# An audio tower in fp32 on one core: feed-forward part computed transposed, offsets moved to ScalarE, expert tables packed, all instruction orders written anew

## Chip, cores and metric

One core of one Trainium2 chip. The metric is the device time of one execution in microseconds (us); lower is better. All arithmetic is float32.

## What is computed

The reference, cut to what matters (x is 64 clips x 750 rows x 256):

```python
# tokenizer: 47 blocks of 16 rows a clip
w     = softmax(blocks @ w_proj_w + b)              # weights of the 16 rows
wmean = sum(w * blocks); wvar = sum(w * (blocks - wmean)**2)
stats = concat(wmean, sqrt(wvar + 1e-8), blocks.max(axis=2))
h     = layernorm(stats @ s_proj_w + s_proj_b) * ln_g + ln_b + pos_emb
# attention: a gated recurrence along the 47 tokens
q, k, v = projections of layernorm(h)               # 8 heads of 64
attn  = softmax over the heads of (q . k) / 8
state = decay * state + (1 - decay) * attn * v      # token after token
h     = h + layernorm((q * state + sigmoid(q * aug)) @ Wo + bo)
# feed-forward
z     = layernorm(h)
shared = (silu(z @ sw1.T) * (z @ sw3.T)) @ sw2.T    # every token
# router: softmax(z @ w_gate.T), 2 of 4 groups, 2 of 8 experts a token; the routed
# rows are scattered by expert number, so they land in the first 8 output rows only
out   = h + shared; out[0, 0:8] += routed
```

## The kernel before, in words

**Tiles.** A tile is two consecutive tokens (blocks) of all 64 clips, 128 partitions; there are 24 tiles (`TILES`). Each tile is loaded twice: as token rows `xt` (one partition a token, 2 MB) for the logits and the maximum, and as block rows `xx` (32 blocks x 4 parts, 2 MB in four DMAs) for the weighted sums, with the squares beside it.

**Stages of a tile.** VectorE makes 16 row products in four parts (`dots`, line 1541: one input in PSUM) and a tree of maxima (`maxima8`, L1552, and `maxima1`, L1556 to L1561: all in SBUF). ScalarE takes the exponentials (`exp_logits`, L744); SyncE brings them from one layout to the other (`place_weights`, four 2 KB DMAs, L426); GpSimd spreads them into a block matrix (`spread_weights`, L543); TensorE forms weighted sums of rows and squares in four column strips (`weighted_sums`, L1143, 16 matmuls of 512 columns). Then follow transposes into `stats`, the projection (`project_stats`, L1168), the normalisation, query, key and value (L1185), the state recurrence split between VectorE (`even_state`, `odd_state`) and GpSimd (`carry_state` L535, `decay_state` L568), the output projection (`project_out`, L1221) and the feed-forward part.

**Normalisation.** GpSimd computes the mean pieces (`mean_of`), the reciprocal deviation by a power (`rstd_of`, L499 and L501) and, for the normalisations 1 and 3, an offset (`offset_of`, L513), all on 128x1; ScalarE then applies scale and offset (`norm`, L787).

**Feed-forward part.** `z` is transposed (L1228) and copied to `zT`. `ffn_up1` (L1234) has the stationary operand `zT` and streams gate and sw1 together, 264 columns; `ffn_up3` (L1240) streams sw3, 256 columns; the tokens come out on the partitions. After `silu_a` and `silu_b` the product `g2` is transposed (`transpose_g`, L1247, into the bank `turned`, which the transposes of the maxima and of `a_in` use too), copied by ScalarE (`evacuate_g`, L854) and multiplied by sw2 (`ffn_down`, L1253). `result` (L1659) adds and SyncE stores.

In the trace each fp32 matmul is two records (a pair of weight load and matmul each), and each transpose is one.

**Routing, at the end.** The router works in two batches (18 tiles early, 6 late) in many short VectorE steps. `table` (L1269) multiplies the first eight token rows by the expert weights, eight columns of weights and 512 streamed, in four passes into three banks; `table_rows` (L864) copies each, `load_tables` rearranges them by four DMAs. `count_chosen` (L1277, L1279) adds up the chosen experts, and six groups of four tiles are transposed (L1286), looked up (L1296) and accumulated (L1307).

**Order.** Every engine has its own order, written out by hand: a start for tiles 0 to 5, a loop (`periods`) of 8 passes, each of two tiles, and an end from tile 20 on. In the body of the loop `at(n)` is the tile n places behind the newest. Semaphores count each stage; `done(engine, stage, tile, lag)` waits for a stage of the tile `lag` before. An engine takes its instructions strictly in that order, so what stands behind a waiting one waits too; this holds for SyncE's DMAs as well. VectorE and GpSimd run beside each other throughout.

```python
            def offset_of(i, tile):
                rstd_of(i, tile)
                done(pool, f"nm{i}", tile)
                done(pool, f"rstd{i}", tile)
                pool.tensor_tensor(offset[i][:], neg_mean[i][:], rstd[i][:], ALU.mult).then_inc(S[f"off{i}"], 1)
```

Of the kernel before, what the change touches and what calls it, by code (L numbers as in the profile page):

```python
# [28 lines left out]
P = 128  # L29
# [64 lines left out]
def audio_tower(nc, a, out):  # L94
    x = a["x"]
    with ExitStack() as ctx:
# [86 lines left out]
        half_tanh, g2, gT = sb("half_tanh", P, D), sb("g2", P, D), sb("gT", P, 2, P)  # L183
# [6 lines left out]
        def carve(name, *shape):  # L190
# [19 lines left out]
        tab_rows = carve("tab_rows", E, 2, E * HID)  # L210
# [34 lines left out]
            ffned3 ffned1 gated htanh g1ed g2ed gTed gTevac downed h3ed""".split()  # L245
        names += "pairwed pairw2ed pairTed pairTevac looked rtanhed acced".split()
        tabbed, tab_rowed = [sem(f"tabbed{b}") for b in range(4)], [sem(f"tab_rowed{b}") for b in range(4)]
# [19 lines left out]
        def at_tile(n):  # L267

            return tile_of(0, n)
# [43 lines left out]
        def _(sp):  # L313
# [81 lines left out]
            def load_tables():  # L395

                for b in range(4):
                    sp.wait_ge(tab_rowed[b], 1)
                done(sp, "summed", at_tile(TILES - 1))
                for s in range(2):  # L400
                    for kind in range(2):
                        sp.dma_start(tab[s * PAIRS:(s + 1) * PAIRS, kind, :],
                                     tab_rows[:, kind, :].rearrange("e (g n) -> e g n", g=E)).then_inc(tab_in, 16)
# [27 lines left out]
            load_sproj()  # L431
            load_rows()
            load_block_rows(at_tile(0))
            load_wide()
            load_late_rows()
            place_weights(at_tile(0))
            load_mats()
            load_token_rows(at_tile(2))
# [3 lines left out]
            load_pos(at_tile(1))  # L442
            load_token_rows(at_tile(3))
            load_block_rows(at_tile(2))
            place_weights(at_tile(2))
            load_pos(at_tile(2))
            load_token_rows(at_tile(4))
            load_block_rows(at_tile(3))
            load_pos(at_tile(3))
            place_weights(at_tile(3))  # L450
            load_block_rows(at_tile(4))
# [3 lines left out]
            load_pos(at_tile(5))  # L455

            with sp.Fori(LAGS // 2, TILES // 2 - 1) as h:
                for c in range(2):
                    at = lambda lag: tile_of(h, c - lag)
                    load_token_rows(at(0))  # L460
                    load_block_rows(at(1))
                    place_weights(at(1))
                    load_pos(at(0))
                    store(at(6))
            load_block_rows(at_tile(21))
            load_token_rows(at_tile(22))
            place_weights(at_tile(21))
            load_last_token_rows(at_tile(23))
            load_pos(at_tile(22))
            store(at_tile(16))  # L470
            load_pos(at_tile(23))
            load_block_rows(at_tile(22))
            store(at_tile(17))
            place_weights(at_tile(22))
            load_experts()
            store(at_tile(18))
            load_last_block_rows(at_tile(23))
            load_first8()
            place_weights(at_tile(23))
            store(at_tile(19))  # L480
            store(at_tile(20))
            store(at_tile(21))
            load_w2()
            store(at_tile(22))
            load_tables()
# [9 lines left out]
        def _(pool):  # L495
# [12 lines left out]

            def offset_of(i, tile):
                rstd_of(i, tile)  # L510
                done(pool, f"nm{i}", tile)
                done(pool, f"rstd{i}", tile)
                pool.tensor_tensor(offset[i][:], neg_mean[i][:], rstd[i][:], ALU.mult).then_inc(S[f"off{i}"], 1)  # L513
# [75 lines left out]
            def table_operands():  # L589

                pool.wait_ge(tab_in, 64)
# [23 lines left out]
            means_of_wo()  # L615
# [3 lines left out]
            spread_weights(at_tile(1))  # L619
            mean_of(1, at_tile(0))  # L620
            add_pos(at_tile(1))
            offset_of(1, at_tile(0))
            spread_weights(at_tile(2))
            residual_bias(at_tile(0))
            rstd_of(0, at_tile(1))
            mean_of(1, at_tile(1))
            mean_of_bo()
            carry_state(at_tile(0))
            offset_of(1, at_tile(1))
            decay_state(at_tile(0))  # L630
            add_aug(at_tile(0))
            rstd_of(2, at_tile(0))
            add_pos(at_tile(2))
# [499 lines left out]
        def _(pe):  # L1133
# [13 lines left out]
            def transpose_maxima(tile):  # L1147
                done(pe, "maxed1", tile)
                done(pe, "gTevac", tile, 4)
                if isinstance(tile[0], int):  # L1150
                    done(pe, "aTevac", tile, 2)
# [945 lines left out]
```

## Time and profile before

| what | value |
|---|---|
| median of 3 runs | 577.99 us (576.18 to 578.15) |
| profiled execution, own time | 578.04 us |
| its span, first to last instruction | 576.0 us |
| TensorE matmul busy | 505.0 us (88%), 2542 records |
| VectorE busy | 480.3 us (83%) |
| ScalarE busy | 396.2 us (69%) |
| GpSimd busy | 294.3 us (51%) |
| mean granted clock of TensorE | 0.985 |
| DMA | 115.62 MB, mean 201 GB/s |

The names in the profile are PE for TensorE (PEld its weight loads, which run beside the matmuls), DVE for VectorE, ACT for ScalarE, POOL for GpSimd, SP for SyncE. Busy times are unions, so an instruction whose tail lies under the next one counts once. A row of the chain tells what the end of the kernel hung on at that time. Tile names of the drain are often `xx`, since its small tensors lie in those buffers.

### The profile page before, as it was taken

To read this page: it belongs to the slowest core of one execution; us is meant where nothing else is said; L and a number is where in the kernel's file an instruction comes from. 1 tells how busy PE (TensorE), PEld (TensorE's weight loads), DVE (VectorE), ACT (ScalarE), POOL (GpSimd) and SP (SyncE) were. 2 spreads that over 40 slices of the span, in tenths; PEclk is the share of its full clock that TensorE was granted. 3 is DMA by queue.
4 is the path that set the end of the run, shared out by engine and by line. 5 is a ranking of instruction groups with operands and counts; after the bars stand their busy time and mean duration, and the time that the engine had idled before them with its cause. 6 is when DMAs were issued, how large, how long until landed. Compare 5 with 4: busy or idle time off the path is not lost.

```text
span 576.0 us, 9709 instructions
## 1 busy us (share of the span) xinstructions
PE 505.0 (88%) x2542; PEld 293.7 (51%) x2542; DVE 480.3 (83%) x1430; ACT 396.2 (69%) x919; POOL 294.3 (51%) x503
## 2 busy tenths in 40 slices
PE   0079879999999999999999999999999898998497
PEld 0024445466556655555565556555565664553384
DVE  5939988999999999999999999999989898743631
ACT  0267788788878887878787878788877787643021
POOL 0015255656665666566756665666846455442211
PEclk9999999999999999999999999999999999999589
DMA  8999899947977797779778978797792970011000
GB/s 300 299 370 297 238 252 270 275 177 172 275 244 215 193 277 233 219 187 281 228 201 208 284 224 203 215 278 234 171 310 108 293 170 10 1 27 74 14 2 1
DMA packets 39785, 115.62 MB, mean 201 GB/s; under 512 B 16833, under 2 KB 23313, under 8 KB 36369
## 3 DMA queue, kind: packets, MB, share of 16 engines
q1 hardware_dynamic: 39618, 115.23, 69.1%
q10 hardware_dynamic: 144, 0.13, 0.4%
q8 instruction: 9, 0.15, 0.1%
q14 instruction: 14, 0.11, 0.1%
HBM read 111.93 MB, written 3.09 MB: 200 GB/s over the span
## 4 chain that ended last, share of the span: by engine, by line
PE 35%; DVE 21%; DMA 14%; issue 11%; POOL 9%; ACT 6%; SPq 3%; DVEq 0%; POOLq 0%; ACTq 0%
DVE product L1541 9%; PE psum L1185 9%; DMA xt<-in_x 8%; PE psum L1143 6%; DMA pos<-in_L_tok_pos_emb 4%; PE psum L1221 4%; PE psum L1168 3%; POOL offset L513 3%; PE psum L1296 2%; POOL rstd L501 2%; PE psum L1253 2%; DVE max L1558 2%; DVE max L1556 2%; DMA xx<-in_x 2%; PE psum L1234 2%
## 5 line engine op out<-in xcount | busy, mean ns | idle before, releaser
L1541 DVE CUSTOM_DVE_ANT_0 product<-xt,psum,wproj_row 128x256 f32<-128x256 f32 x384 | 161.3, 475 | 5.4 <-DMA xt<-in_x 2.8
L1185 PE MATMUL psum<-mats,aT 128*128 128x512 f32 x288 | 136.2, 595 | 1.2 <-DVE state L1624 0.6
L740 ACT ACTIVATE xx<-xx 128x4096 f32<-128x4096 f32 x24 | 86.6, 3606 | 9.2 <-DMA xx<-in_x 9.1
L1143 PE MATMUL psum<-xx,spread 128*32 128x512 f32 x768 | 90.2, 611 | 3.0 <-issue 1.6
L1168 PE MATMUL psum<-mats,stats 128*128 128x256 f32 x288 | 68.2, 386 | 8.2 <-ACT stats L767 8.1
L1185 PEld LDWEIGHTS psum<-mats,aT 128*128 128x128 f32 x288 | 50.9, 190 | 40.1 <-issue 36.8
L1168 PEld LDWEIGHTS psum<-mats,stats 128*128 128x128 f32 x288 | 52.9, 190 | 24.0 <-ACT stats L767 16.3
L568 POOL TENSOR_TENSOR decayed<-state,decay 128x256 f32<-128x256 f32 x24 | 32.3, 1348 | 54.8 <-DVE state L1619 54.8
L501 POOL TENSOR_TENSOR rstd<-ve,const 128x1 f32<-128x1 f32 x96 | 52.7, 549 | 7.5
L1143 PEld LDWEIGHTS psum<-xx,spread 128*32 128x32 f32 x768 | 23.5, 112 | 64.0 <-issue 62.1
L1552 DVE TENSOR_TENSOR max<-xt 128x2048 f32<-128x2048 f32 x24 | 55.8, 2324 | 0.2 <-DMA xt<-in_x 0.2
L559 POOL TENSOR_TENSOR late<-late 128x512 f32<-128x512 f32 x24 | 33.6, 1400 | 36.3 <-DVE late L1630 36.3
L1221 PE MATMUL psum<-mats,late 128*128 128x256 f32 x192 | 47.5, 390 | 1.6 <-POOL late L559 1.6
L543 POOL TENSOR_TENSOR spread<-weight,const 128x512 f32<-128x512 f32 x24 | 26.4, 1099 | 43.4 <-DMA weight<-expo 43.4
L499 POOL TENSOR_TENSOR ve<-var,const 128x1 f32<-128x1 f32 x96 | 18.8, 196 | 54.8 <-ACT squared L793 26.9
L1221 PEld LDWEIGHTS psum<-mats,late 128*128 128x128 f32 x192 | 34.6, 189 | 21.8 <-POOL late L559 17.0
L513 POOL TENSOR_TENSOR offset<-neg_mean,rstd 128x1 f32<-128x1 f32 x48 | 40.6, 846 | 6.9
L1153 PE MATMUL psum<-const,max 128*128 128x128 f32 x48 | 10.5, 301 | 32.0 <-DMA const<-in_const 30.7
L802 ACT ACTIVATE squared<-h,mean_part 128x256 f32<-128x256 f32 x48 | 24.1, 503 | 13.3 <-POOL mean_part L506 13.3
L767 ACT ACT_TABLE_LOAD x24 | 30.8, 1283 | 0.5
L1541 DVE DVE_READ_ACCUMULATOR2_ANT logit<- 128x1 f32 x384 | 31.1, 81 | 0.0
L1556 DVE TENSOR_TENSOR max<-max 128x1024 f32<-128x1024 f32 x24 | 29.8, 1243 | 0.0
(182 smaller groups left out, 1021.6 us busy)
## 6 DMA issues: line engine op xcount, KB each, us to landing
xx<-in_x SPq DMA_DIRECT2D x92, 512.0 KB, 12.4
xt<-in_x SPq DMA_DIRECT2D x22, 2048.0 KB, 9.3
pos<-in_L_tok_pos_emb SPq DMA_DIRECT2D x24, 128.0 KB, 2.9
tower_out<-h SPq DMA_DIRECT2D x23, 128.0 KB, 2.5
mats<-in_mats SPq DMA_DIRECT2D x1, 2828.0 KB, 16.9
xt<-in_x SPq DMA_DIRECT2D x4, 512.0 KB, 7.7
xt<-in_experts SPq DMA_DIRECT2D x1, 2048.0 KB, 8.9
weight<-expo SPq DMA_DIRECT2D x96, 2.0 KB, 8.1
```

What stands on the lines that cost most here:

```text
L501: pool.tensor_tensor(rstd[i][:], ve[i][:], minus_half, ALU.pow).then_inc(S[f"rstd{i}"], 1)
L513: pool.tensor_tensor(offset[i][:], neg_mean[i][:], rstd[i][:], ALU.mult).then_inc(S[f"off{i}"], 1)
L559: pool.tensor_tensor(oT[tile[1]], qs, aug, ALU.add).then_inc(S["oTed"], 1)
L568: pool.tensor_tensor(decayed[:], state[tile[1]][:, :, 0:P:2], decay[:], ALU.mult).then_inc(S["decayedd"], 1)
L740: act.activation(xx[p][:, 1, :], xx[p][:, 0, :], ACT.Square).then_inc(S["squared"], 1)
L1143: last = pe.matmul(bank[0][s * BL:(s + 1) * BL, :], spread[:, s, j, :], xx[p][:, :, col:col + D], start=(j == 0), stop=(j == JR - 1), tile ...
L1168: last = pe.matmul(token_p[:, 0:D], stats[p][:, c, :], sproj[:, c, :], start=False, stop=(c == 5), skip_group_check=True)
L1185: last = pe.matmul(to, aT[:, c, :], w[:, c, :], start=(c == 0), stop=(c == 1))
L1221: last = pe.matmul(out_p[:, 0:D], oT[p][:, c, :], wo[:, c, :], start=False, stop=(c == NC - 1), skip_group_check=True)
L1541: last = dve.tensor_tensor_reduce(out=product[:, j, :], in0=xt[p][:, c * D:(c + 1) * D], in1=wproj_p[:, 0:D], scale=1.0, scalar=wproj_b, o ...
L1552: dve.tensor_tensor(max8[:], xt[p][:, 0:half], xt[p][:, half:], ALU.max).then_inc(S["maxed8"], 1)
L1556: dve.tensor_tensor(max8[:, 0:4 * D], max8[:, 0:4 * D], max8[:, 4 * D:8 * D], ALU.max).then_inc(S["maxed4"], 1)
```

## The change

The feed-forward products swap their operands, so that the hidden units come out on the partitions, and `transpose_g`, `evacuate_g` and `gT` go. `offset_of` goes from GpSimd; `norm` on ScalarE computes the offset itself. The four table passes become one group in four column strips of bank 0, with a table in halves of 64 columns, and eight DMAs rearrange it. `keep_running` issues products of the state tile with itself that nothing reads: 12 at the start after the first exponentials, 3, 6 and 2 in the drain. All orders are written anew.

```diff
-            def offset_of(i, tile):
...
             def norm(i, dst, src, tile, name):
 
+                done(act, f"nm{i}", tile)
+                done(act, f"rstd{i}", tile)
+                act.activation(offset[i][:], neg_mean[i][:], ACT.Copy, scale=rstd[i][:, 0:1]).then_inc(S[f"off{i}"], 1)
                 done(act, f"off{i}", tile)
...
             def ffn_up1(tile):
                 done(pe, "zTevac", tile)
+                for m in range(2):
+                    for c in range(2):
+                        pe.matmul(bank[6][:, m * P:(m + 1) * P], gate_up1[:, c, E + m * P:E + (m + 1) * P], zT[:, c, :],
+                                  start=(m == 0 and c == 0), stop=(c == 1), skip_group_check=True)
                 for c in range(2):
-                    last = pe.matmul(bank[6][:, 0:E + D], zT[:, c, :], gate_up1[:, c, :], start=(c == 0), stop=(c == 1))
+                    last = pe.matmul(bank[6][:, D:D + E], zT[:, c, :], gate_up1[:, c, 0:E], start=False, stop=(c == 1), skip_group_check=True)
...
             def ffn_up3(tile):
+                for m in range(2):
+                    for c in range(2):
+                        last = pe.matmul(bank[7][:, m * P:(m + 1) * P], up3[:, c, m * P:(m + 1) * P], zT[:, c, :], start=(c == 0), stop=(c == 1))
...
             def ffn_down(tile):
-                done(pe, "gTevac", tile)
+                done(pe, "g2ed", tile)
                 for c in range(2):
-                    last = pe.matmul(bank[7][:, 0:D], gT[:, c, :], down[:, c, :], start=(c == 0), stop=(c == 1))
+                    last = pe.matmul(bank[7][:, 0:D], g2[:, c * P:(c + 1) * P], down[:, c, :], start=(c == 0), stop=(c == 1))
...
+            def tables():
+                pe.wait_ge(experts_in, 16)
+                done(pe, "reluedv", at_tile(TILES - 1))
                 for c in range(2):
+                    for b in range(4):
+                        w = (w1, w3)[b // 2]
+                        last = pe.matmul(bank[0][b * BL:b * BL + E, :], z_first[:, c, 0:E], w[:, c, :, (b % 2) * HID // 2:(b % 2 + 1) * HID // 2],
+                                         start=(c == 0), stop=(c == 1), tile_position=(0, b * BL))
...
             def count_chosen():
...
                 pe.matmul(bank[3][:, 0:E], ones, mine[:], start=True, stop=False)
+                done(pe, "qsed", at_tile(TILES - 1))
+                keep_running(6)
                 pe.wait_ge(route, COUNT_READY)
...
+            def keep_running(n):
+                for _ in range(n):
+                    pe.matmul(qvu[:, :], state[1][:, 0, :], state[1][:].rearrange("p c n -> p (c n)"), start=True, stop=True)
...
+            pe.wait_ge(state_zero, 1)
+            done(pe, "exped", at_tile(0))
+            keep_running(12)
             pe.wait_ge(const_in, 16)
```

In the drain TensorE's end now reads `ffn_up3(23)`, `keep_running(3)`, `count_chosen()`, `ffn_down(23)`, `keep_running(2)`, then the pairs. The new loop bodies, in the order of each engine (the number is the place behind the newest tile):

```
TensorE  transpose_z 6, transpose_u 5, transpose_maxima 2, transpose_q 5, ffn_up1 6, transpose_a 4, ffn_up3 6, query 4,
         transpose_stats 2, project_out 5, key 4, project_stats 2, ffn_down 6, value 4, weighted_sums 1
VectorE  even_state 5, dots(part 3) 1, odd_state 5, logit_max 1, query_state 5, token_scale 3, silu_a 6, variance 2,
         invert_sum 1, silu_b 6, maxima8 1, maxima1 1, dots(0) 0, attention_scale 5, residual 5, key_query 4, token_out 3,
         scores 4, dots(1) 0, head_sum 4, result 6, weigh_value 4, dots(2) 0
ScalarE  evacuate_z 6, evacuate_maxima 2, augment_tanh 5, evacuate_a 4, gate_and_tanh 6, mean_and_square 2, exp_logits 1,
         seed_out 5, seed_token 2, evacuate_q 4, evacuate_stats 2, square_out 5, squares 1, square_h2 5, square_token 2,
         square_h1 3, exp_scores 4, ffn_in 5, attention_in 3
GpSimd   decay_state 5, residual_bias 5, rstd(0) 3, add_aug 5, rstd(2) 5, spread_weights 1, mean(3) 5, mean(1) 3,
         rstd(3) 5, rstd(1) 3, carry_state 4, add_pos 2
SyncE    load_token_rows 0, place_weights 1, load_block_rows 0, store 6, load_pos 1
```

Before, the bodies had these: TensorE `weighted_sums 2` fifth after `key 4`; GpSimd `spread_weights 2` third; ScalarE `exp_logits 1`, `exp_scores 4` one after the other; VectorE `maxima8 1` after `scores 4` and `maxima1 1` between `even_state 4` and `odd_state 4`; SyncE `load_token_rows 0, load_block_rows 1, place_weights 1, load_pos 0, store 6`. At the start SyncE now issues the block rows of tile 0, then `place_weights(0)`, then the constants, the rows, the token rows of tile 2 and the matrices; before, the constants came before `place_weights(0)` and the matrices before those token rows. At the end `load_experts` moves from before `store(18)` to after `store(20)`, and `load_tables` from after `store(22)` to before `store(21)`.

## Rows read from the trace of the kernel before

**Rows 1.** Windows: us, then PE, PEld, DVE, ACT, POOL busy, clock, DMA share, GB/s.

```profile
140.91:179.76 38.85, 37.31 (x193) 21.99 (x193) 36.76 (x113) 31.08 (x72) 24.72 (x40) 1.00 0.79 230
...
0.00:115.00 115.00, 76.08 (x361) 37.45 (x362) 91.33 (x277) 71.10 (x157) 39.69 (x72) 1.00 0.97 288
413.00:500.00 87.00, 81.37 (x406) 47.67 (x405) 75.72 (x215) 63.77 (x152) 45.97 (x90) 1.00 0.56 158
...
545.00:550.00 5.00, 4.67 (x15) 3.83 (x16) 3.27 (x6) 0.00 (x0) 0.00 (x0) 0.50 0.04 13
```

**Rows 2.** Chain of waits, one pass of the loop: start us, us, what.

```profile
183.62 1.72 PE psum L1185 x4
185.34 3.57 PE psum L1143 x32
189.28 0.86 PE psum L1253 x4
190.14 0.44 PE psum L1207 x4
...
208.19 2.06 POOL offset L513
```

**Rows 3.** Timeline beside the long offset; then three lines' durations (min/median/max).

```profile
188.53 2.28 DVE L1552 TENSOR_TENSOR max<-xt 128x2048 f32<-128x2048 f32 x1
188.81 2.06 POOL L513 TENSOR_TENSOR offset<-neg_mean,rstd 128x1 f32<-128x1 f32 x1
...
L1558 DVE TENSOR_TENSOR max<-max x24: 691/1111/1636, 20.9 to 475.2; 128x512 f32<-128x512 f32 x24
...
L1561 DVE TENSOR_TENSOR max<-max x24: 424/832/1281, 21.7 to 476.6; 128x256 f32<-128x256 f32 x24
...
L513 POOL TENSOR_TENSOR offset<-neg_mean,rstd x48: 189/190/2057, 58.8 to 525.9; 128x1 f32<-128x1 f32 x48
```

**Rows 4.** Timeline of two kinds of weight load; a small ScalarE copy's group.

```profile
569.26 0.30 PEld L1520 LDWEIGHTS psum<-const,xx 128*128 128x128 f32 x2 [0.97 <-DVE xx L2048]
...
189.00 0.73 PEld L1253 LDWEIGHTS psum<-mats,gT 128*128 128x128 f32 x4
...
L843 ACT ACTIVATE z_first<-psum 128x4 f32 x16 | 3.1, 194 | 0.0
```

**Rows 5.** Timeline of the start: weighted sums of tile 0, and what waits.

```profile
33.45 6.48 PE L1143 MATMUL psum<-xx,spread 128*32 128x512 f32 x32 [1.25 <-ACT xx L740]
...
40.86 0.48 DVE L1573 SCALAR_TENSOR_TENSOR mean_var<-psum,inv_sum,mean_sq 128x256 f32<-128x256 f32 x1 [8.13 <-ACT mean_sq L750]
```

**Rows 6.** Tile weight: DMA landing times; SyncE's issues in one tile of the loop.

```profile
DMA to landing us min/median/max: 2.3/8.1/14.7
...
181.77 3.20 SPq L332 DMA_DIRECT2D xx<-in_x  x4
188.58 2.54 SPq L426 DMA_DIRECT2D weight<-expo  x4
```

**Rows 7.** Chain of waits: a late token load, then pieces of the drain.

```profile
416.09 13.78 DMA xt<-in_x
...
518.34 1.81 PE psum L1269 x4
...
536.45 0.33 DVE xx L1747
...
541.61 0.39 ACT gT L854
542.05 2.09 PE psum L1253 x4
...
545.33 1.94 PE psum L1286 x8
547.27 3.71 PE psum L1296 x8
...
551.59 1.73 PE psum L1296 x8
```

More of the change, by code:

```diff
@@ L1238, in ffn_up3 @@
                 done(pe, "zfirst", tile)
-                for c in range(2):
-                    last = pe.matmul(bank[7][:, 0:D], zT[:, c, :], up3[:, c, :], start=(c == 0), stop=(c == 1))
-                last.then_inc(S["ffned3"], 1)
-            def transpose_g(tile):
-                done(pe, "g2ed", tile)
-                done(pe, "aTevac", tile, -2)
-                for c in range(2):
-                    last = pe.transpose(turned[:, c * P:(c + 1) * P], g2[:, c * P:(c + 1) * P], ident)
-                last.then_inc(S["gTed"], 1)
@@ new lines, in _ @@
+            project_out(at_tile(0))
+            transpose_stats(at_tile(3))
+            query(at_tile(1))
+            key(at_tile(1))
+            project_stats(at_tile(3))
+            value(at_tile(1))
+            weighted_sums(at_tile(4))
+            def period(at):
+                transpose_z(at(6))
+                transpose_u(at(5))
+                transpose_maxima(at(2))
+                transpose_q(at(5))
+                ffn_up1(at(6))
+                transpose_a(at(4))
+                ffn_up3(at(6))
@@ L1468, in _ @@
-            key(at_tile(21))
+            value(at_tile(21))
             weighted_sums(at_tile(23))
+            transpose_u(at_tile(21))
             transpose_z(at_tile(20))
-            value(at_tile(21))
+            transpose_a(at_tile(22))
+            transpose_q(at_tile(21))
+            ffn_up1(at_tile(20))
+            query(at_tile(22))
             transpose_stats(at_tile(23))
-            ffn_up1(at_tile(20))
-            transpose_q(at_tile(21))
-            transpose_a(at_tile(22))
@@ L1501, in _ @@
             ffn_up1(at_tile(22))
-            table(0)
+            tables()
             project_out(at_tile(23))
             ffn_up3(at_tile(22))
-            transpose_g(at_tile(22))
-            table(2)
             ffn_down(at_tile(22))
@@ L1904, in _ @@
             periods(dve, period)
+            token_scale(at_tile(19))
+            variance(at_tile(20))
+            even_state(at_tile(17))
+            dots(at_tile(21), 3)
+            odd_state(at_tile(17))
+            logit_max(at_tile(21))
             silu_a(at_tile(16))
             query_state(at_tile(17))
-            invert_sum(at_tile(20))
             silu_b(at_tile(16))
             maxima8(at_tile(21))
-            dots(at_tile(21), 1)
+            maxima1(at_tile(21))
+            token_out(at_tile(19))
@@ L1920, in _ @@
-            result(at_tile(16))
-            logit_max(at_tile(21))
-            variance(at_tile(20))
             weigh_value(at_tile(18))
-            maxima1(at_tile(21))
+            dots(at_tile(22), 1)
             even_state(at_tile(18))
-            invert_sum(at_tile(21))
-            dots(at_tile(22), 0)
+            dots(at_tile(22), 2)
+            variance(at_tile(21))
             odd_state(at_tile(18))
+            dots(at_tile(22), 3)
+            token_scale(at_tile(20))
+            query_state(at_tile(18))
```

798 lines of the change are left out of this document (370 added, 428 removed).

## The prediction

> **What bounds the kernel now.** I read the windows first. One pass of the loop is two tiles; all eight passes take 38.85 us, with TensorE busy 37.3 of it, VectorE 36.8, ScalarE 31.1 and GpSimd 24.7, and the DMA engines 0.79 [rows 1]. So two engines are nearly full and neither quite. Up to 115 us the DMA engines are 0.97 busy; from 413 to 500 us TensorE still has 81.4 of 87.0 us; and in the drain the granted clock falls to 0.50 of 2.4 GHz, the 1.2 GHz level [rows 1]. Next the chain of waits through a pass [rows 2]: it runs down TensorE, crosses to VectorE and comes back over GpSimd and ScalarE. Its largest piece outside the two full engines is one offset of GpSimd, 2.06 us. The timeline shows why [rows 3]: that 128x1 multiply starts 0.28 us after VectorE's 128x2048 maximum and ends when the maximum ends. Elsewhere the same instruction takes 0.19 us. VectorE pays as well: the 128x512 and 128x256 maxima take 0.69 and 0.42 us at their shortest and 1.11 and 0.83 us at the median, while GpSimd's decay and position adds run beside them.
>
> The Trainium skill (SBUF — State Buffer, Who interferes with whom) says that a VectorE instruction with two SBUF inputs contends with a GpSimd instruction that reads SBUF. The trace agrees, with 2.06 us against 0.19; by a full block until the first has ended, as its Summary has it, the same sum comes out.
>
> **TensorE's floor.** A floor is the pitch of the pieces in the chain [rows 2]. Four 512-column records take 1.72 us, 0.43 each, so query, key and value are 5.16 us a tile; the weighted sums 3.57; twelve 256-column records at 0.215 (0.86 for four) 2.58 for the projection; eight of them 1.72 for the output projection; twenty transpose records at 0.11 (0.44 for four) 2.20; the FFN 0.89 (0.86 x 264/256) + 0.86 + 0.86. Sum 17.8 us a tile, 35.7 a pass, of 38.85. VectorE's floor is its busy time less 2 x (0.42 + 0.41) of stretched maxima: 35.1.
>
> **The transposed FFN.** Two transpose records go: -0.22 us a tile. The first product was four 264-column records (0.89); it becomes eight of 128 columns and four of 8, each with a 128x128 load. Two such loads span 0.30 us at 0.19 each, so a load's pitch is 0.11 [rows 4], the same as the array time of 128 columns (half of 0.215). A load does run under the matmul before it: four loads take 0.73 us beside matmuls at a 0.215 pitch [rows 4]. So the first product costs 12 x 0.11 = 1.32, +0.43; the second 8 x 0.11 = 0.88, +0.02. Net +0.23 us a tile: floor 18.1, 36.2 a pass. What goes on the other side is a hop: the ScalarE copy of 0.39 us [rows 7] and its hand-offs, off the path except in the drain. Bounds for the pitch: 0.11, and 0.22 if load and matmul followed one another. I take 0.11, since the load and the 256-column rows both show overlap, though no row has both at 128.
>
> **Offsets on ScalarE.** 48 GpSimd multiplies become 48 activations of 128x1. The nearest row is the 128x4 copy, 0.194 us [rows 4]; bounds 0.08 and 0.28. Where GpSimd needed 0.19 us unhindered the path is even; where it needed 2.06, 1.87 us go from the chain of each pass. ScalarE gets about 0.4 us a pair against 0.39 x 2 taken away, and 31.1 of 38.85 busy covers it; without that cover it would be at most 0.8 us a pass.
>
> **The new loop order.** I walked it with these pieces. From the first transpose, even_state starts near 1 us, the last dots end near 3, query_state near 4; add_aug runs until 5.6 just before the big maximum, and GpSimd then waits for its next square. So the maxima at 5.6 to 10 meet almost no GpSimd reads: 0.83 us of VectorE a tile comes back. The late waits are close to one another (output projection wanted at 5.9, its operand there at 5.7; the scores' exponential near the reciprocal at 15.9), so some hand-offs will remain. Chain arithmetic gives 38.85 - 1.87 - 0.42 + 0.3 = 36.9; the floor is 36.2; the offset alone would give 37.0. I take 37.1, about 0.9 over the floor: 8 x 1.75 = **-14.0 us**. Bounds: 36.3 (-20) and 38.5 (-3).
>
> **The start.** The weighted sums of tile 0 run at the 1.2 GHz level, 6.48 us, and VectorE stands 8.13 us for what follows [rows 5]. Twelve unread products (24 records of 512 columns) now run while the constants load, so the sums should take 3.6: -2.9. The constants are queued ahead of the rows, but behind the placing of tile 0's weights, which waits for its exponentials. The same bytes have to come, with the DMA engines 0.97 full, so little more can be had: **-2.5**, bounds -6 and +3. The products cost nothing as long as they end before the constants and the squares are in; wholly at the low level they would take 24 x 0.86 = 20.6 us and push the sums back, which is the +3.
>
> **413 to 500 us.** The same lifting of contention for some four tiles (3.3 us of VectorE), and token rows that took 13.78 us on the chain [rows 7] and are now issued earlier against the block rows: **-3**, bounds -8 and +2, as TensorE has only 5.6 us idle there.
>
> **The drain.** Four passes over the expert tables cost 1.81 us each one after another [rows 7], three of them in the chain of the last two tiles; side by side in four column strips they cost one: -3.6. At the low clock the down projection takes 2.09 us against 0.86, the first transposes 1.94 against 0.9, the first look-ups 3.71 against 1.73 [rows 7]: -4.2 if the unread products keep the clock. The last tile's transposes and copy go: -1.2. Price of the products: three and six at 0.86 after up3 end near 538.3, while the count's operand is ready at 536.8 [rows 7] and 0.8 of that gap lies under the weights' steps: +0.7; the last two, 1.72, against a result and pair step of 1.3: +0.4. Gate records +0.2. Sum **-7.7**, bounds -10 and -2. Eight table DMAs for four cost SyncE 2.4 us more, covered by some 10 us until the pairs want them; the expert load now waits for store 20 and has some 18 us of cover. Both would fall on the drain if late.
>
> **The sum.** -14.0 - 2.5 - 3 - 7.7 = -27.2. The profiled execution took 578.04 us (576.0 span and 2.04 around it), the median is 577.99, so both give **551 us**. A measurement of this kernel tells about 0.5% (2.9 us) from no change.
>
> **The rivals.** *Weight loads bind TensorE (0.09).* If twenty 128-column pairs a tile go at 0.16 instead of 0.11, the floor is 19.1, a pass 39 us, the loop gives nothing: 578 + 1 - 13.2 = 566. Against it: the overlap in rows 4; for it: the two pitches are equal, so nothing is spare. The Trainium skill (TensorE: Matmul & The Clock Gate, Back-to-back issue gap) gives 81 ns a pair at 128 columns where the array alone would take 56, a factor of 1.45; an estimate by it is that same 0.16, and no row of before has such a pair.
>
> *Placing decides the period, and it gets slower (0.10).* The exponentials, the placing by four DMAs, the spreading and the weighted sums, which had two periods, now stand in one. Exponentials end near 5.3 us; the last DMA is issued near 7.2. The median landing of these is 8.1 us, the shortest 2.3 [rows 6]. With 8.1 the spread ends at 16.5 and the sums at 20.2 us, against 19.4 now: +0.77 x 16 = +12.3, start and tail give nothing, the drain -7.7: 583. For it: the median. Against it: the placing was issued behind token rows and then 2 MB of block rows, which four DMAs issue just ahead [rows 6]; the new order puts only the 2 MB of token rows ahead, some 6 us earlier, and the block rows behind, so I expect landing near 10.5 and 2 us of slack. The point is a landing of 6 us; past 8 it costs more than everything else brings.
>
> *The contention moves (0.12).* Spreading or another GpSimd read falls under the maxima after all, a pass stays at 38.4: 562. *The loop reaches its floor (0.12):* 36.3 a pass, 544.
>
> **How the numbers follow.** The forecast has 0.57, its own range 544 to 559. All cases but placing are faster; with the edges of the bounds I give faster 0.87, same 0.04, slower 0.09. The range 540 to 571 leaves out the slower rival and the far ends.
>
> **What would show it.** A pass of 36.4 to 37.9 us; no GpSimd or maximum row stretched beside the other (offset gone from GpSimd, 128x512 maximum near 0.69); FFN records at 0.11 pitch; weight DMAs landing well before the sums; clock 1.00 to the end; one 1.8 us table group. A pass over 38.5 us with spread waiting on the DMA, or FFN pairs at 0.16 and up, would make it wrong.

## The result, and the profile of the changed kernel

The changed kernel takes 559.03 us (median of four runs, 556.74 to 561.03); the kernel before took 577.78 in the same comparison. The ratio is 0.967, interval 0.9644 to 0.9698: 18.8 us faster, where 27.2 were forecast. The profiled execution is the longest of the four, 561.03 us with a span of 558.2.

The page of the changed kernel: engine rows, chain by engine, and a DMA row (KB each, us to landing).

```profile
PE 511.5 (92%) x2828; PEld 320.1 (57%) x2828; DVE 467.5 (84%) x1430; ACT 405.7 (73%) x943; POOL 235.9 (42%) x455
...
PE 70%; DMA 8%; ACT 6%; DVE 6%; issue 5%; POOL 2%; SPq 2%; DVEq 0%; POOLq 0%; ACTq 0%
...
weight<-expo SPq DMA_DIRECT2D x96, 2.0 KB, 3.3
```

The chain is TensorE for 70% of the span. L1310 in the lines below stands for the 46 records of the 23 unread products. The transfers that place the weights land 3.3 us after their issue at the median, where it was 8.1 [rows 6].

Windows of the changed kernel: one pass of the loop, then the run cut at VectorE's reductions of the logits of tiles 5, 20 and 23 (columns as in rows 1).

```profile
177.73:214.14 36.41, 36.41 (x213) 23.50 (x213) 35.47 (x115) 31.90 (x74) 18.52 (x36) 1.00 0.87 245
...
0.00:108.20 108.20, 77.83 (x366) 39.12 (x366) 82.23 (x260) 67.09 (x143) 26.99 (x53) 0.97 1.00 297
108.20:381.10 272.90, 272.72 (x1587) 175.77 (x1587) 265.50 (x842) 238.83 (x553) 138.29 (x271) 1.00 0.86 242
381.10:452.90 71.80, 69.03 (x382) 44.63 (x381) 66.50 (x190) 58.51 (x143) 38.12 (x71) 1.00 0.72 200
452.90:558.20 105.30, 91.95 (x499) 60.59 (x497) 53.25 (x143) 41.27 (x107) 32.45 (x62) 0.95 0.09 29
```

The same cuts in the kernel before:

```profile
0.00:109.90 109.90, 71.33 (x338) 35.25 (x342) 87.06 (x270) 67.40 (x145) 35.32 (x65) 1.00 0.96 291
109.90:401.30 291.40, 279.88 (x1445) 164.96 (x1440) 275.77 (x842) 233.16 (x542) 185.43 (x300) 1.00 0.80 227
401.30:467.30 66.00, 62.73 (x330) 38.02 (x322) 58.33 (x179) 51.60 (x128) 38.26 (x69) 1.00 0.80 225
467.30:576.00 108.70, 91.01 (x440) 55.50 (x438) 59.17 (x145) 44.02 (x110) 35.27 (x70) 0.92 0.10 24
```

Read the first column of the two against each other: start -1.7, fifteen tiles of the loop -18.5, the three tiles behind it **+5.8**, the rest -3.4, together -17.8, the difference of the spans. The loop gave more than forecast and TensorE is busy 272.72 of 272.90 us: it is a bound (the run with half of the FFN's depth, below, shows a second one as near). The stretch behind the loop lost, and there TensorE does 69.03 us of work where it did 62.73.

Each of these figures is from one execution. The traces of the experiments below give the scatter. The first cut lies at 105.6 to 109.1 us with the new start and at 108.5 to 109.9 with the old, so the -1.7 is not firm. The three tiles behind the loop take 66.0, 66.9 and 69.0 us in the three kernels in the old order, and 71.3 to 72.6 in the new order, but for two runs whose loop was slowed (75.7 and 78.4). The loss there is real, and some 3 to 6 us.

Part of it is a distance. Before, VectorE started the result of tile 0 3.5 us after the logits' reduction of tile 5 (113.4 and 109.9), and now it starts it 13.3 us after (121.5 and 108.2). Of the 9.8 us, 3.5 are a longer way of each tile from its reduction to its result (101.1 us in the loop before, 104.6 now); the rest comes with the shorter pass itself, as five tiles now take some 6 us less. So at either cut more late work is still to be done. TensorE's records show which (query, key and value in the first stretch, then in the third, each before and after):

```profile
L1185 PE MATMUL psum<-mats,aT 128*128 128x512 f32 x32 | 15.4, 605 | 0.9 <-ACT aT L819 0.5 <-DVE state L1624 0.3
L1170 PE MATMUL psum<-mats,aT 128*128 128x512 f32 x24 | 11.2, 597 | 0.0
...
L1185 PE MATMUL psum<-mats,aT 128*128 128x512 f32 x40 | 19.0, 597 | 0.3 <-DVE state L1624 0.3
L1170 PE MATMUL psum<-mats,aT 128*128 128x512 f32 x48 | 22.7, 596 | 0.2 <-DVE state L1602 0.2
```

Eight records fewer stand ahead of the first cut and eight more behind the loop, and eight of the output projection likewise (16 and 8, then 24 and 32): some 5.2 us of TensorE's work that is left over when the loop ends. Another 2.6 us of that stretch are only the cut: one more projection of a tile (48 records for 36) falls ahead of the reduction of tile 23, and 12 fewer behind it. Smaller differences go the other way.

One pass of the loop, chain of waits of the changed kernel (start us, us, what):

```profile
179.12 0.89 PE psum L1221 x8
180.02 0.35 PE psum L1224 x4
...
180.63 0.89 PE psum L1231 x8
```

The chain never leaves TensorE in the pass. L1221 and L1231 are the transposed FFN products: eight records of 128 columns, each with its own 128x128 load, in 0.89 us, 0.11 each; the four of 8 columns (L1224) take 0.35, 0.09 each, where 0.11 was reckoned. That is far above what 8 columns need by the pitch of the others, so there something else than the columns is the limit.

Timeline of the same pass around the large maximum:

```profile
183.05 2.29 DVE L1530 TENSOR_TENSOR max<-xt 128x2048 f32<-128x2048 f32 x1
185.37 1.23 DVE L1534 TENSOR_TENSOR max<-max 128x1024 f32<-128x1024 f32 x1
186.63 0.69 DVE L1536 TENSOR_TENSOR max<-max 128x512 f32<-128x512 f32 x1
186.69 0.68 POOL L499 TENSOR_TENSOR ve<-var,const 128x1 f32<-128x1 f32 x1 [3.57 <-ACT squared L794]
187.36 0.42 DVE L1539 TENSOR_TENSOR max<-max 128x256 f32<-128x256 f32 x1
```

GpSimd stands idle for 3.57 us, waiting for ScalarE's square, and under that gap lie the two large maxima. All four maxima run at their shortest (0.69 and 0.42 for the small ones, against medians of 1.11 and 0.83 [rows 3]). A GpSimd step of 128x1 still takes 0.68 us beside the 128x512 maximum.

The drain of the changed kernel, chain of waits:

```profile
499.00 1.88 PE psum L1247 x16
...
500.90 0.59 ACT xx L858
...
511.19 1.91 PE psum L1231 x8
513.10 2.60 PE psum L1310 x6
...
515.83 5.25 PE psum L1310 x12
...
524.57 2.07 PE psum L1237 x4
526.64 3.41 PE psum L1310 x4
...
531.36 1.99 PE psum L1276 x8
```

VectorE at the count, from the timeline:

```profile
521.30 0.17 DVE L1730 COPY xx<-psum 128x8 f32<-128x8 f32 x1 [2.17 <-PE psum L1259]
```

One table group of 1.88 us stands where three of 1.81 were on the chain, but four copies of its result (L858, 0.59 us each) now stand on it too. The products are on the chain themselves: the count's VectorE copy waits 2.17 us for its matmul, and the last two products (3.41 us) hold back the transposes of the pairs. The down projection before them takes 2.07 us all the same, at the 1.2 GHz level: the clock was granted at 0.50 from 525 to 530 us. The first look-ups do come down, from 3.71 us to 1.99. From the last gate to the end it is 47.0 us, where it was 46.5.

This is one execution, and the clock falls elsewhere in others. `exp1_early` (below) has the same drain instructions; its chain:

```profile
515.48 5.25 PE psum L1310 x12
...
524.23 1.13 PE psum L1237 x4
525.36 1.72 PE psum L1310 x4
```

The pause ahead of the down projection is the same (3.4 us), but here the clock is granted at 1.00 from 520 to 530 us, the down projection takes 1.13 us, the last two products 1.72, the pairs' copy on VectorE waits 0.53 us for them and not 2.31, and from the last gate to the end it is 44.1 us. So the same instructions differ by 2.9 us here, and no single trace prices the products.

### The profile page after: what moved, and what is told of

Its sections match the earlier page's. It is cut to its first block, busy times and chain, and to the rows that moved or that the text cites. A ratio compares the mean times of both kernels' runs of the same rounds, so it can differ in the third digit from the quotient of the medians.

```text
span 558.2 us, 10263 instructions
## 1 busy us (share of the span) xinstructions
PE 511.5 (92%) x2828; PEld 320.1 (57%) x2828; DVE 467.5 (84%) x1430; ACT 405.7 (73%) x943; POOL 235.9 (42%) x455
## 4 chain that ended last, share of the span: by engine, by line
PE 70%; DMA 8%; ACT 6%; DVE 6%; issue 5%; POOL 2%; SPq 2%; DVEq 0%; POOLq 0%; ACTq 0%
PE psum L1170 17%; PE psum L1126 12%; PE psum L1151 9%; DMA xx<-in_x 7%; PE psum L1206 6%; PE psum L1221 4%; PE psum L1237 3%; PE psum L1231 3%; PE psum L1310 2%; PE psum L1276 2%; PE psum L1198 2%; PE psum L1142 2%; PE psum L1192 1%; PE psum L1213 1%; PE psum L1224 1%
## 5 line engine op out<-in xcount | busy, mean ns | idle before, releaser
L734 ACT ACTIVATE xx<-xx 128x4096 f32<-128x4096 f32 x24 | 86.6, 3609 | 13.1 <-DMA xx<-in_x 13.1
L1126 PE MATMUL psum<-xx,spread 128*32 128x512 f32 x768 | 87.4, 595 | 4.4 <-POOL spread L537 3.5
L1170 PEld LDWEIGHTS psum<-mats,aT 128*128 128x128 f32 x288 | 52.2, 190 | 38.8 <-issue 35.8
L1151 PEld LDWEIGHTS psum<-mats,stats 128*128 128x128 f32 x288 | 55.7, 195 | 21.4 <-issue 9.3
L499 POOL TENSOR_TENSOR ve<-var,const 128x1 f32<-128x1 f32 x96 | 28.2, 294 | 86.6 <-ACT squared L794 77.3
L501 POOL TENSOR_TENSOR rstd<-ve,const 128x1 f32<-128x1 f32 x96 | 58.2, 606 | 7.5
L1206 PE MATMUL psum<-mats,late 128*128 128x256 f32 x192 | 45.7, 381 | 0.6 <-POOL late L553 0.6
L1310 PE MATMUL psum<-state 128*128 128x512 f32 x46 | 24.4, 687 | 17.3 <-ACT expo L738 17.3
L562 POOL TENSOR_TENSOR decayed<-state,decay 128x256 f32<-128x256 f32 x24 | 17.8, 743 | 49.6 <-DVE state L1597 49.6
L553 POOL TENSOR_TENSOR late<-late 128x512 f32<-128x512 f32 x24 | 30.6, 1275 | 18.3 <-DVE late L1608 18.3
L1237 PE MATMUL psum<-mats,g 128*128 128x256 f32 x96 | 25.9, 394 | 4.5 <-DVE g L1630 4.5
```

The costliest lines, as they stand in the source:

```text
L501: pool.tensor_tensor(rstd[i][:], ve[i][:], minus_half, ALU.pow).then_inc(S[f"rstd{i}"], 1)
L553: pool.tensor_tensor(oT[tile[1]], qs, aug, ALU.add).then_inc(S["oTed"], 1)
L734: act.activation(xx[p][:, 1, :], xx[p][:, 0, :], ACT.Square).then_inc(S["squared"], 1)
L1126: last = pe.matmul(bank[0][s * BL:(s + 1) * BL, :], spread[:, s, j, :], xx[p][:, :, col:col + D], start=(j == 0), stop=(j == JR - 1), tile ...
L1151: last = pe.matmul(token_p[:, 0:D], stats[p][:, c, :], sproj[:, c, :], start=False, stop=(c == 5), skip_group_check=True)
L1170: last = pe.matmul(to, aT[:, c, :], w[:, c, :], start=(c == 0), stop=(c == 1))
```

## The experiments

Each comparison with the kernel before was made on the same chip. Three theories stood after the result: (A) the loop's gain is GpSimd's contention with VectorE lifted, by the offset or by the order; (B) it is the balance of the waits by the new order; (C) the products cost what they save.

**Without the unread products.**

```diff
-                keep_running(6)
...
-            keep_running(12)
...
-            keep_running(3)
...
-            keep_running(2)
```

> The changed kernel without any of the 23 unread products. My forecast had them bring 4.2 us of clock in the drain against 1.1 us of price, and 2.9 us at the start: by that theory this is 5 to 6 us slower than the changed kernel. The trace of the changed kernel says otherwise: VectorE waits 2.2 us for the count behind the six, the transposes of the pairs wait 2.3 us behind the last two, and only 2.8 us of look-ups and transposes come back; by it this is 0 to 3 us faster. The loop stays at 36.4 us a pass by both.

Measured: 558.07 us, ratio 0.965 (0.9621 to 0.9678), not told apart from the kernel with them (0.967). Its drain, chain of waits:

```profile
523.59 2.09 PE psum L1237 x4
...
528.81 2.50 PE psum L1275 x8
```

Down projection 2.09 us (2.07 with the products), transposes (1.94) and part of the first look-ups at the low level, and yet the first look-ups end at 531.31 us, with the products at 533.35. This alone is within the 2.9 us by which two executions of one drain differ. The runs say more: beside the next kernel, which keeps the eleven products of the drain, on the same chip and with six executions each, this one is 2.9 us shorter (558.07, 556.29 to 559.07, against 560.98, 557.12 to 561.72). So the products bring nothing, and those of the drain probably cost 2 to 3 us.

**Without the twelve at the start alone.**

```diff
-            keep_running(12)
```

> The changed kernel without the twelve unread products at the start, those of the drain kept. If the start is bound by its DMAs, the weighted sums of tile 0 go back to some 6.5 us, but nothing of it reaches the loop: within 1.5 us of the changed kernel. If the products carry the start: 3 us slower.

Measured: 560.98 us, 0.9699 (0.9665 to 0.9732), not told apart from the changed kernel. The weighted sums of tile 0 take 6.55 us instead of 3.64, but the projection behind them 4.22 instead of 4.75. Windows of this kernel, over the sums and over the projection, and the twelve products at the start of the changed kernel (24 records, min/median/max in ns):

```profile
31.00:38.00 7.00, 6.55 (x32) 1.57 (x32) 2.08 (x11) 3.31 (x17) 0.21 (x1) 1.00 1.02 433
...
44.00:49.00 5.00, 4.50 (x14) 3.58 (x15) 2.65 (x13) 4.97 (x14) 0.67 (x2) 0.67 0.98 234
...
L1310 PE MATMUL psum<-state x24: 592/592/1190, 17.3 to 29.3; 128*128 128x512 f32 x24
```

The long sums stand in a window whose granted clock reads 1.00, and so do the first products (17.3 to 20 us), though they take 1190 ns where the later ones take 592. From 17.3 to 19.9 us three of them fill 2.58 us, 0.86 each; that is the pitch of the same records at a granted 0.50 in the drain (four in 3.41 us), and double the 0.43 that follows. The column reads 1.00 in the changed kernel also from 10 to 15 us, when TensorE had done nothing. So at the start it can't be used, and the durations, which are nearly double, put the sums at the 1.2 GHz level, as the prediction had them. The products do nearly halve the time of the sums, but no gain of it is seen behind them.

**Offsets on GpSimd again**, in the new order.

```diff
+            def offset_of(i, tile):
+                rstd_of(i, tile)
...
+                pool.tensor_tensor(offset[i][:], neg_mean[i][:], rstd[i][:], ALU.mult).then_inc(S[f"off{i}"], 1)
...
-                act.activation(offset[i][:], neg_mean[i][:], ACT.Copy, scale=rstd[i][:, 0:1]).then_inc(S[f"off{i}"], 1)
```

> The changed kernel with the 48 offsets back on GpSimd (0.19 us each), the new order kept. If the order is what takes the small GpSimd instructions out from under the maxima, a pass stays at 36.4 to 36.7 us and the time within 3 us. If moving the offsets to ScalarE is what removed the 1.87 us of each pass, a pass returns to 38 us or more: 13 us slower or more.

Measured: 562.32 us, 0.9723 (0.969 to 0.9755). A pass takes 36.41 us as in the changed kernel. The loop's gain does not need the move. The result of tile 23 is 3.3 us later (530.0 for 526.7), but 0.9 of it is there at the first cut already (109.1 for 108.2), before the loop; what the move gives lies outside the loop and near the edge of what can be told.

**Offsets on ScalarE in the old order**, the other side of it.

```diff
-                pool.tensor_tensor(offset[i][:], neg_mean[i][:], rstd[i][:], ALU.mult).then_inc(S[f"off{i}"], 1)
...
+                act.activation(offset[i][:], neg_mean[i][:], ACT.Copy, scale=rstd[i][:, 0:1]).then_inc(S[f"off{i}"], 1)
```

> The kernel before, its own order, with the 48 offsets computed by ScalarE. The chain of the old loop holds one offset of 2.06 us under the big maximum in each pass. If that is a real link, 1.9 us less 0.1 go from each pass: 37.1 us, 14 us faster than before. If the reciprocal deviation behind it (0.2 and 0.55 us, the same engine) falls under the same maximum instead, or another stage is as late, 0 to 5 us.

Measured: 578.06 us, 1.0009 (0.9988 to 1.003): nothing. Its chain of waits and its timeline at the place where the offset was:

```profile
207.11 2.20 POOL ve L499
```

```profile
206.98 2.28 DVE L1549 TENSOR_TENSOR max<-xt 128x2048 f32<-128x2048 f32 x1
207.08 2.23 POOL L499 TENSOR_TENSOR ve<-var,const 128x1 f32<-128x1 f32 x1
```

The next GpSimd instruction takes the blocked one's place: a 128x1 step that elsewhere takes 0.19 us takes 2.23 under the maximum, and the pass keeps its 38.85 us. The blocked time belongs to whatever GpSimd reads under the maximum, and not to the instruction that happened to stand there.

**The transposed FFN alone**, in the old order.

```diff
-                act.activation(gate[:, bass.ds(t, 1), :].rearrange("p a e -> p (a e)"), bank[6][:, 0:E], ACT.Copy).then_inc(S["gated"], 1)
...
-            def transpose_g(tile):
...
+                for m in range(2):
+                    for c in range(2):
+                        pe.matmul(bank[6][:, m * P:(m + 1) * P], gate_up1[:, c, E + m * P:E + (m + 1) * P], zT[:, c, :],
+                                  start=(m == 0 and c == 0), stop=(c == 1), skip_group_check=True)
```

> The kernel before, its own order, with the feed-forward part transposed and nothing else. TensorE gets 0.2 to 0.25 us more a tile by the sum of pitches (+0.5 a pass on 37.3 busy), and one transpose with its ScalarE copy goes. If the loop of before hangs on its chain, which runs on TensorE for half a pass: 0 to +4 us. If the missing hop is worth more: up to 5 us faster.

Measured: 574.84 us, 0.9958 (0.9935 to 0.9981), 2.5 us faster; a pass takes 38.5 us. It does not slow the loop, and its hop removed is worth little alone.

**Half of the FFN's depth.** The first and third FFN products are made over one of the two halves of the depth, the other products as they are (the gate's product is whole). TensorE has eight records of 0.11 us less a tile.

```diff
-                    for c in range(2):
+                    for c in range(1):
```

> The changed kernel with half of the depth of the first and third feed-forward product left out (eight of sixteen 128-column records a tile, 0.88 us; the result is not the reference's). If TensorE alone bounds the loop, a pass falls from 36.4 to 34.7 us. If VectorE (35.5 busy) is just behind, it stops at 35.5 to 36.0.

Measured: one run, 556.24 us. A window in the loop, a little shorter than a pass, and the chain there:

```profile
177.70:213.50 35.80, 34.69 (x194) 21.30 (x193) 34.86 (x111) 31.44 (x74) 18.12 (x36) 1.00 0.86 246
```

```profile
192.97 0.40 ACT e_score L824 x2
193.85 0.37 DVE u L1588
```

Over the 7.5 passes between the cuts (107.7 and 379.7 us) a pass is 36.3 us, against 36.4: with TensorE relieved of 1.8 us, only 0.1 comes off. The chain then runs on VectorE, with a wait for the exponential of the scores. So VectorE's path, idle time and all, is as long as TensorE's: the loop stands on both.

**Maxima behind the scores**, as in the old order.

```diff
-                maxima8(at(1))
-                maxima1(at(1))
...
+                maxima8(at(1))
+                maxima1(at(1))
```

> The changed kernel with one thing of the loop's old order put back: VectorE's maxima stand behind the scores, where GpSimd's small steps of the normalisations follow at once, instead of ahead of them. If the gain of the loop is that those steps no longer fall under the maxima, they stretch again (a 128x1 row of 2 us or more in each tile) and a pass goes from 36.4 to 38 us or more: 12 us slower or more. If the gain is a better balance of the whole order, a pass stays under 37.2.

Measured: 616.54 us, 1.0681 (1.0654 to 1.0707). Its chain of waits:

```profile
211.32 8.63 DMA xt<-in_x
```

This leaves open the question that it was made for. The token buffer comes free later, its load is issued later, and VectorE waits for the rows: a pass takes 43.3 us. GpSimd's steps are stretched again (L499 up to 2.17 us), but what that costs can't be taken out of it.

**One GpSimd read under the maximum**, and nothing else moved on any other engine.

```diff
                 add_aug(at(5))
+                carry_state(at(4))
                 rstd_of(2, at(5))
...
-                carry_state(at(4))
```

> The changed kernel with one GpSimd instruction of the loop (the carried state, 0.75 us, wanted only in the next period) moved to where GpSimd now waits while VectorE's maxima run; nothing else moves. If a GpSimd read and the maxima shut each other out, the carry takes some 2 us there and one maximum is held up by part of 0.75 us. If VectorE's own time (35.5 of 36.4 us a pass) leaves that much room, the pass stays within 0.3 us and the kernel within 3 us; if VectorE is as tight as TensorE, a pass gets up to 1.5 us longer and the kernel up to 12 us slower. Without contention: carry 0.75 us, nothing moves.

Measured: 564.89 us, 0.979 (0.9771 to 0.981). Timeline:

```profile
182.31 2.29 DVE L1530 TENSOR_TENSOR max<-xt 128x2048 f32<-128x2048 f32 x1
182.34 2.85 POOL L529 TENSOR_TENSOR carried<-state,decay 128x256 f32<-128x256 f32 x1
184.63 1.65 DVE L1534 TENSOR_TENSOR max<-max 128x1024 f32<-128x1024 f32 x1
...
200.77 0.75 POOL L529 TENSOR_TENSOR carried<-state,decay 128x256 f32<-128x256 f32 x1
200.82 2.84 DVE L1530 TENSOR_TENSOR max<-xt 128x2048 f32<-128x2048 f32 x1
```

It meets the maximum in both tiles of a pass. In one it starts 0.03 us after the maximum: GpSimd's multiply takes 2.85 us for 0.75, and VectorE's next maximum 1.65 for 1.23. In the other it starts 0.05 us ahead, keeps its 0.75, and the maximum takes 2.84 for 2.29. So whichever starts second waits, and VectorE pays in both, 0.42 and 0.55 us. The pass grows from 36.4 to 37.2 us, 0.8 x 8 = 6.4 us, about what it lost by the medians (5.9), and no more than VectorE's 0.97. This is theory A by itself, at one place.

**Block rows issued ahead of the weights' placing**, the slower rival made real.

```diff
+                    load_block_rows(at(0))
                     place_weights(at(1))
-                    load_block_rows(at(0))
```

> The changed kernel with the block rows issued ahead of the placing in the loop, as before the change. This is the slower rival made on purpose: the weights land behind 4 MB. By the hand walk there are some 2 us of slack and landing goes from about 3 us to 8 or more, so a pass grows to 37.5 to 41 us and the kernel is 9 to 35 us slower than the changed one. If the placing has much slack, nothing moves.

Measured: 667.11 us, 1.1535 (1.1493 to 1.1576). A wait from 180 to 290 us (us in total, times, longest), the placing's landing time, and the chain at one tile:

```profile
POOL spread L537 <- DMA weight<-expo: 31.8, 4, 8.5
```

```profile
DMA to landing us min/median/max: 1.8/11.2/13.2
...
185.08 11.43 DMA weight<-expo
...
197.68 5.29 PE psum L1126 x32
```

Landing goes from 3.3 to 11.2 us, and a tile takes 25.0 us instead of 18.2. The mechanism of the rival is there. Its price of 0.77 us a tile was for a landing of 8.1 us, which no run in the new order has; with the 3.1 us more of landing the same sum gives 3.9, and 6.8 were measured. Some 1.7 of the difference is the clock, which the rival left out: the weighted sums take 5.29 us for 3.57, at a granted clock of 0.68 from 197.6 to 203 us, behind the wait for the placing.

**Fewer products in the drain** (three instead of six right ahead of the late count, none after the last down projection).

```diff
-                keep_running(6)
+                keep_running(3)
...
-            keep_running(2)
```

> The changed kernel with three unread products ahead of the late count instead of six and none after the last down projection. VectorE no longer waits 2.2 us for the count, the pairs' transposes no longer wait 2.3 us; the clock may be lower for the first look-ups, at most 2.8 us. So 1.5 to 4.5 us faster than the changed kernel; 0 to 1 if the clock falls as it does without any.

Measured: 558.79 us, 0.9664 (0.9629 to 0.9699): no difference to be told.

**The same, with the four table copies behind the last tile's gate.**

```diff
-            table_rows()
...
+            table_rows()
```

> Three unread products ahead of the late count, none after the last down projection, and the four copies of the expert tables (0.6 us each) behind the last tile's gates instead of ahead of its squares. The copies stand in the chain of the changed kernel for 2.4 us, so this takes 2 to 4 us off drain_33 if nothing else is as late; 0 to 1 us if the table's way to the look-ups then ends last.

Measured: 557.45 us, 0.9652 (0.9634 to 0.967), the shortest of all, 20.3 us under before; but its interval overlaps with the changed kernel's. Its chain:

```profile
521.40 1.14 PE psum L1237 x4
...
526.18 3.48 PE psum L1276 x8
```

From the reduction of tile 23 to its gate it is 58.9 us, with the copies ahead of the gate 58.8 (`drain_33`): TensorE's output projection and third FFN product fill the place of the copies on the chain, so their 2.4 us were no cost of their own. Here the down projection is quick (1.14 us, granted clock 1.00 from 515 to 520 us) and the look-ups are slow instead (3.48 us, clock 0.57 from 525 to 530): the low level comes at another place.

**Exponentials of tile 1 earlier at the start.**

```diff
+            exp_logits(at_tile(1))
...
-            exp_logits(at_tile(1))
...
+            dots(at_tile(1), 3)
+            logit_max(at_tile(1))
             variance(at_tile(0))
             maxima8(at_tile(2))
-            dots(at_tile(1), 3)
-            logit_max(at_tile(1))
```

> The changed kernel with the last row products and the exponentials of tile 1 ahead of the variance of tile 0, so that the placing of tile 1 and the loads queued behind it on SyncE start some 7 to 10 us earlier. If the start is bound by the DMA engines (1.0 busy up to 105 us), within 1.5 us of the changed kernel. If it is bound by when loads are issued: 3 to 8 us faster.

Measured: 560.37 us, 0.9703 (0.9674 to 0.9732). The placing of tile 1 is issued at 36.39 us instead of 43.11, and no gain that can be told comes of it; up to 105 us the DMA engines are full in either kernel.

## Why the prediction was right and where it was wrong

The direction and the range held: 559.0 against 551, inside 540 to 571. Part by part:

- **TensorE's floor**: right. 36.2 us a pass forecast, 36.41 measured with TensorE never idle. The pitch of the new FFN pairs is 0.11 us, the lower bound, so the 128x128 loads don't bind the 128-column records. The Trainium skill (TensorE: Matmul & The Clock Gate, Back-to-back issue gap) gives 81 ns a pair at 128 columns against 56 for the array alone, from which the prediction had its estimate of 0.16 us; the 0.89 us for eight records does not agree, and the measurement decides.
- **The loop, -14.0**: too small. Over the 7.5 passes between the cuts 13.1 was forecast and 18.5 came. The rival "the loop reaches its floor" is what happened; the 0.9 us left for hand-offs in each pass was not there.
- **Its reason**: half wrong. The step "the offset alone would give 37.0" is false: alone it gave nothing, since the next instruction falls under the same maximum, and without it the new order gives the whole. What did it is the new order. The walk had this order leave GpSimd idle under the maxima, and it does; that this, and not the balance of the waits, is the larger part is not shown (see Open). The Trainium skill (SBUF — State Buffer, Who interferes with whom) says that the order of issue decides which of the two engines is blocked; the trace agrees, with 2.85 us for 0.75 on GpSimd when it starts second and 2.84 for 2.29 on VectorE when GpSimd starts first.
- **The start, -2.5**: the sums of tile 0 went from 6.48 to 3.64 us as reckoned, and the front of the pipeline gained 1.7, which is within the scatter. The reason, the 1.2 GHz level, holds by the durations (1190 ns for 592 among the products themselves). But the next projection gives 0.5 us of it back, and the kernel without the twelve products is not told apart. The DMA engines stay full there, as the prediction had seen, and it counted 2.5 us all the same.
- **413 to 500 us, -3**: this is the step that failed. It took the same lifting of contention for four more tiles and did not ask in which state the loop leaves the pipeline. Between the reductions of tiles 20 and 23 there came +5.8, with 6.3 us more work for TensorE. Some 5.2 us of TensorE's work that the old order does ahead of the first cut are left for behind the loop, and 2.6 are only the place of the last cut. I had read each stage's place within a period, but not how many us its late stages trail the early ones. How the 3 to 6 us divide between this work and other waits is not shown.
- **The drain, -7.7**: it gave -3.4 from tile 23's reduction on, and nothing from the last gate on. The clock did not stay at 1.00 to the end: the -4.2 for it came for the transposes and the first look-ups, but for the down projection only in some executions: 2.07 us in one and 1.13 in another of the same instructions. The price of +0.7 at the count was too low (2.17 us). That of +0.4 for the last two is right where the clock holds (VectorE waits 0.53 us) and too low where it doesn't (2.31). In all, leaving the products out does not lengthen the drain. The table's three groups of 1.81 us became one of 1.88, which is the forecast -3.6.
- **Placing decides**: it did not. Landing is 3.3 us, under the point of 6. With the block rows ahead the same mechanism gives 667 us at a landing of 11.2; its price, carried on to that landing, is a little over half of what was measured, and the clock was missing in it.

In sum the loop gave 5.4 us more than forecast (up to the cut at tile 20), what lies behind it 14.0 less (+2.4 for -11.6, half a pass of the loop among it), and the start 0.8 less. So the spans differ by 17.8 us, 9.4 short of the 27.2 forecast. That the time fell inside the range is in part luck: two errors went against one another.

**Open.** How the loop's 2.4 us a pass divide between contention and the balance of waits. One GpSimd read at the maximum of each tile costs 0.8 us a pass, by holding VectorE up for 0.97. The old order held VectorE up for 1.66 us a pass (0.42 and 0.41 in each tile, by the decay and position steps); an estimate at the same rate is 1.4 of the 2.4 us. But the experiment for the whole was spoiled by the token buffer, and half the FFN shows that VectorE's path is as late as TensorE's. The transposed FFN alone gives 0.35 us a pass in the old order; the new order without it was not tried. Maxima late with a third token buffer would tell them apart; it wasn't tried. Why the same drain instructions keep the full clock in one execution and not in another is open too.

## What to carry to other kernels

Where two engines contend for memory, ask what stands next in the queue before you move the blocked instruction away: only an order that leaves the other engine idle under the long operation gets the time back. When a software pipeline is reordered, measure the distance from the first stage of a tile to its last, and count each stage's instructions ahead of the loop and behind it: what the start no longer does comes back behind the loop. And a filler that is to hold the clock has to be priced as work on the chain, against the same kernel without it, over several executions.

## What the runs showed of the hardware that had not been expected

- A 128x128 fp32 load with 128 columns behind it goes at 0.11 us a pair, eight in 0.89 us: the pitch is that of the columns alone (half of 0.215 for 256). With 8 columns behind it, four pairs take 0.35 us.
- A 128x1 step of GpSimd waits for a maximum as a larger one does: 2.23 us for 0.19. Whichever engine starts second waits: a maximum that starts 0.05 us behind a GpSimd multiply of 0.75 takes 2.84 us for 2.29.
- Four transfers of 2 KB land in 3.3 us with token rows ahead of them and in 11.2 with the block rows also ahead; with that a pass takes some 50 us.
- Full TensorE work before a pause did not always protect what came after it. After twelve records of 0.44 us and a pause of 3.4 us, four records took 2.07 us in one execution, at a clock granted at 0.50 from 525 us on; in another of the same instructions, with the same pause, they took 1.13, at 1.00.
- At the start of this trace the granted clock reads 1.00 while equal records take first 1190 and then 592 ns; there the durations tell the level, and the column doesn't.
